# Causal mask in 32-row blocks, maximum parts added unspread, loads by buffer, and five small steps moved off VectorE

### What does this kernel compute?

```python
# L0: causal self attention (a=0), cross attention (a=1), MLP
def _mha(x, kv, Wq, Wk, Wv, mask, causal):
    Q, K, V = (einsum('bsd,hdk->bhsk', ...) * mask[:, None] for ...)   # 16 heads of 16
    energy = einsum('bhsk,bhtk->bhst', Q, K)
    lengths = jnp.sum(energy[:, :, 0, :] != 0, axis=-1)
    energy = jnp.where(cols >= lengths, -jnp.inf, energy)
    if causal: energy = jnp.where(cols[None, :] > cols[:, None], -jnp.inf, energy)
    return softmax(energy / sqrt(dk)) @ V * mask
mask0 = 1 - all(x == 0, axis=2)
x1 = layernorm(x + _mha(x, x, ..., mask0, causal=True))
mask1 = 1 - all(x1 == 0, axis=2)
x2 = layernorm(x1 + _mha(x1, context, ..., mask1, causal=False))
z = relu(x2 @ fc1_w.T + fc1_b) * mask0
x = layernorm(x2 + (z @ fc2_w.T + fc2_b) * mask0)
# L1 (a=2): rmsnorm, grouped-query attention with rotary embedding, + mask, o; rmsnorm, silu MLP
h = rmsnorm(x, ln1_w); kv = rmsnorm(context, ln1_w)
x = x + softmax(rope(h@Wq) @ rope(kv@Wk).T / 8 + mask) @ (kv@Wv) @ Wo
x = x + silu(rmsnorm(x, ln2_w) @ Wgate) * (rmsnorm(x, ln2_w) @ Wup) @ Wdown
# L2 (a=3): layer norms, Q = q @ Wq + bq, ..., softmax, x + out @ Wo + bo
# L3 (a=4): Q = x @ Wq + bq, ..., scores * (0.5*mask + 0.5), clip to +-50, softmax, layer norm
```

### What does the change do?

- The causal mask leaves VectorE. Two bfloat16 tables of four blocks, made by GpSimd at the start, are added in PSUM by 16 products of 32 rows and 128 columns, in `nat` and in `flip` of attention 0. `soft` of attention 0 becomes the same reduction as that of attentions 1 and 3.
- The maxima are written where the high half of each float32 word is the bfloat16 part, so two of four operations of `parts` go. `spread` becomes a copy of 128x128; `shift` picks the parts by 16 products of 128 columns instead of 4 of 512, and the penalty is added in `flip` by 4 products of 512 columns.
- The masked queries of stages 3 and 4 go to ScalarE (four activations in place of two VectorE operations), as do the rms scaling, the values copy of stage 2, and the zero-row test (absolute value with sum; GpSimd compares it). The count of the length rides on the comparison; the product of 1/denominator and the row mask is joined with the normalization.
- SyncE has an order of its own, in which each buffer is loaded when its last reader has gone.
- All the orders and BANKS are new. Before, sequences 0 to 2 ran ahead and 3 followed; now 0 to 3 go closer together, and 4 to 7 after them.

```diff
@@ orders (cut) @@
+    "SP":
+        "ctx.0.0.0 ctx.0.0.1 ctx.0.0.2 mask1.0.0.0 ctx.0.0.3 mask1.0.0.1 mask1.0.0.2 mask1.0.0.3 x_in.0.0.0 xT.0.0.0 "
...
@@ by_query @@
+                if a == 0:
+                    causal_blocks(before_key)
...
+            def causal_blocks(mask):
+
+                once(pe, sem("picked"), 1)
+                once(pe, sem("causal"), 2 * R)
+                for r in range(R):
+                    cols = slice(32 * r, 32 * r + 32)
+                    for u in range(U):
+                        out = scores_ps[:, u, :].rearrange("p (k s) -> p k s", k=HU)[:, :, cols]
+                        same = ident_b[rows_of(u), rows_of(u)].unsqueeze(1).to_broadcast([32, HU, 32])
+                        nc.tensor.matmul(out, mask[rows_of(u), r, :], same, start=False, stop=False,
+                                         skip_group_check=True)
@@ flip @@
+                if a < 2:
+                    for u in range(U):
+                        nc.tensor.matmul(scores_ps[:, u, :], pen[rows_of(u), b % G, :],
+                                         pick[rows_of(u), :, :].rearrange("p k s -> p (k s)"), start=True, stop=False,
+                                         skip_group_check=True)
                 if a == 0:
-                    once(pe, sem("picked"), 1)
-                    for u in range(U):
-                        nc.tensor.matmul(scores_ps[:, u, :].rearrange("p (k s) -> p k s", k=HU), causal_b[:, :],
-                                         ident_b[:, :].unsqueeze(1).to_broadcast([P, HU, P]), start=True, stop=False,
-                                         skip_group_check=True)
+                    causal_blocks(after_query)
@@ shift @@
-                pe.wait_ge(sem("spread"), SHIFTED[a, b] + 1)
-                for u in range(U):
-                    lhsT = pen[rows_of(u), b % G, :] if a < 2 else plain_ones[rows_of(u), :]
-                    last = nc.tensor.matmul(scores_ps[:, u, :], lhsT,
-                                            shifts[rows_of(u), :, :].rearrange("p k s -> p (k s)"),
-                                            start=False, stop=True, skip_group_check=True)
+                read_out(pe, f"l{a}", b)
+                for k in range(HU):
+                    for u in range(U):
+                        last = nc.tensor.matmul(scores_ps[:, u, k * S:(k + 1) * S], pick[rows_of(u), k, :],
+                                                lifted[rows_of(u), :], start=False, stop=True,
+                                                skip_group_check=True)
@@ heads_out (ScalarE) @@
+                    if a < 2:
+                        ins = nc.scalar.activation(qT[:, g, :, e, :], ps, ACT.Identity, scale=scale)
+                    else:
+                        for c in range(C):
+                            ins = nc.scalar.activation(qT[:, g, c, e, :], ps[:, c, :], ACT.Identity, scale=scale,
+                                                       bias=head_bias[:, a - 3, c, e:e + 1])
@@ scalar_program @@
+                elif name == "rows_in":
...
+                    nc.scalar.activation(zn[:, g, :], (xs if a else x_in)[:, g, :], ACT.Abs,
+                                         accum_out=total[:, a, g:g + 1]).then_inc(sem(f"total{a}"), 1)
+                elif name == "rms_norm":
...
+                    nc.scalar.activation(zn[:, g, :], xs[:, g, :], ACT.Copy, scale=rstd[:, g, 0:1])\
+                        .then_inc(sem(signal), 1)
+                elif name == "kv2":
+                    ps = take(act, "kv2", b)
+                    nc.scalar.activation(v64[:, g, :, :], ps[:, D:2 * D].rearrange("p (g d) -> p g d", g=NKV),
+                                         ACT.Copy).then_inc(sem("v64"), 1)
@@ three_parts, spread_parts (VectorE) @@
-                link(nc.vector.tensor_copy(parts[:, :, 0:HU], top[:, :, :]))
-                link(nc.vector.tensor_tensor(left[:, :, :], top[:, :, :], parts[:, :, 0:HU], ALU.subtract))
-                link(nc.vector.tensor_copy(parts[:, :, HU:2 * HU], left[:, :, :]))
-                nc.vector.tensor_tensor(parts[:, :, 2 * HU:3 * HU], left[:, :, :], parts[:, :, HU:2 * HU],
-                                        ALU.subtract).then_inc(sem("parted"), 1)
+                link(nc.vector.tensor_tensor(left, top, high[:, :, 0:HU], ALU.subtract))
+                nc.vector.tensor_tensor(last_part, left, high[:, :, HU:2 * HU], ALU.subtract)\
+                    .then_inc(sem("parted"), 1)
...
-                release(nc.vector.tensor_tensor(
-                    shifts[:, :, :], ps[:, 0:P].unsqueeze(1).to_broadcast([P, HU, S]),
-                    const("spread").unsqueeze(2).to_broadcast([P, HU, S]), ALU.mult), f"l{a}", b)
-                read_out(dve, f"l{a}", b)
-                nc.vector.nop().then_inc(sem("spread"), 1)
+                release(nc.vector.tensor_copy(lifted[:, :], ps[:, 0:P]), f"l{a}", b)
@@ SyncE @@
-                for name, a, b, u in PE_ORDER:
+                for name, a, b, u in order("SP"):
...
+                    elif name == "ctx":
+                        once(sp, sem("ctx_ln"), b + 1)
+                        sp.dma_start(ctx[:, g, :], ctx_d[after]).then_inc(loaded("ctx", after)[0], 16)
```

More of the change, by code:

```diff
@@ L55 @@
 COLS = ["fc1b", "rms1", "rms2", "bq3", "bk3", "bv3", "gq", "betaq", "gkv", "betakv", "bq4", "bk4", "bv4"]
-CONSTS = [("headq", PAIR), ("bd", 8), ("pick", 4), ("spread", 4), ("ones", 1), ("empty", 1), ("base", 1), ("unused", 1),
-          ("expo", 2), ("iota", 128), ("ident", 128), ("causal", 128), ("cosq", 128), ("sinq", 256), ("cosk", 128),
+CONSTS = [("headq", PAIR), ("bd", 8), ("pick", 4), ("row", 4), ("empty", 1), ("base", 1), ("unused", 1),
+          ("expo", 2), ("iota", 128), ("ident", 128), ("cosq", 128), ("sinq", 256), ("cosk", 128),
           ("sink", 256)]
@@ L81 @@
     "PE":
[51 rows of a table removed]
-    "ACT":
[42 rows of a table removed]
-    "DVE":
[65 rows of a table removed]
-    "POOL":
[21 rows of a table removed]
[51 rows of a table added]
+    "ACT":
[49 rows of a table added]
+    "DVE":
[59 rows of a table added]
+    "POOL":
[26 rows of a table added]
 }
 BANKS = (
-    "0010010200202022201321222231232332132322131122132312021203211323223113232123210210101001201201012132"
-    "3213131321213013010323321312301322321002010123120021202102321031020232302020230323230112010121201120"
-    "3110210002203023302030230023200101010310030132230232321031021201210220202010232101012312321233210131"
-    "21323213120303023223012120303103131001013131301320030323230321012010101001022021021021"
+    "0010010102201222201020220221321102103002323322301331300130310310303130120131213023121123132023032323"
+    "2301203101032323121232321213100201012121010220101231302311301032320302323023010103101131232123121202"
+    "3323033023230230300330322302220202030030320133031033031231212132112121123203230332132123012120210303"
+    "13010300303122120303013131130031310110303120213200202131321313202232302030233030201031"
 )
@@ L351, in build @@
         kbias = sb("kbias", [P, 2, C])
+        head_bias = sb("head_bias", [P, 2, C, PAIR])
         vbias = sb("vbias", [P, 2, C])
@@ L388, in build @@
         negmax = sb("negmax", [P, 4, HU])
-        top = sb("top", [P, U, HU])
-        left = sb("left", [P, U, HU])
-        parts = sb("parts", [P, U, 32], bf16)
-        shifts = sb("shifts", [P, HU, S], bf16)
-        plain_ones = sb("plain_ones", [P, S], bf16)
+        words = sb("words", [P, U, 32])
+        lifted = sb("lifted", [P, S], bf16)
         ident_b = sb("ident_b", [P, P], bf16)
-        causal_b = sb("causal_b", [P, P], bf16)
-        absmax = sb("absmax", [P, G])
+        after_query = sb("after_query", [P, R, P], bf16)
+        before_key = sb("before_key", [P, R, P], bf16)
+        total = sb("total", [P, 2, G])
         live = sb("live", [P, 2, G])
@@ L407, in build @@
         rden = sb("rden", [P, G, H])
-        rdenm = sb("rdenm", [P, G, H])
         q0 = sb("q0", [P, 2, Q0])
@@ L420, in build @@
         gen_ps = es.enter_context(nc.psum_tensor("gen_ps", [P, N_GEN, 512], fp32))
+        top, left, last_part = (words[:, :, HU * t:HU * t + HU] for t in range(3))
+        high = words[:, :, :].bitcast(bf16).rearrange("p u (w half) -> p u w half", half=2)[:, :, :, 1]
         names = {}
@@ L656, in transposed_scores @@
                             qT[rows_of(u), g, c, :, :].rearrange("p e s -> p (e s)"),
-                            start=(c == 0 and a != 0), stop=alone, skip_group_check=True)
+                            start=(c == 0 and a > 1), stop=alone, skip_group_check=True)
                 return last
@@ L680, in lift @@
                 ps = begin(f"l{a}", b)
-                end(nc.tensor.matmul(ps[:, 0:P], parts[:, :, :].rearrange("p u r -> p (u r)"), ident_b[:, :],
+                end(nc.tensor.matmul(ps[:, 0:P], high.rearrange("p u w -> p (u w)"), ident_b[:, :],
                                      start=True, stop=True), f"l{a}", b)
             def shift(a, b):
```

(150 more changed lines are left out.)

### What did one profiled run look like?

One profiled execution on the slowest core, in us unless ns is written; L12 is line 12 of the kernel. 1 busy time (PEld: TensorE's weight loads), 2 busy tenths in 40 slices (PEclk: granted clock), 3 DMA queues, 4 the chain that ended last, 5 costly groups with the idle time before them and its releaser, 6 DMA issues.

```text
span 571.4 us, 14406 instructions; the slowest of 8 cores (566.9 to 571.4 us)
## 1 busy us (share of the span) xinstructions
PE 518.2 (91%) x5736; PEld 423.7 (74%) x5736; DVE 399.4 (70%) x1476; ACT 247.9 (43%) x706; POOL 158.1 (28%) x305
## 2 busy tenths in 40 slices
PE   4978787979999999999999689889999999999975
PEld 3756566758987888876977567768887899798743
DVE  0898879886465566797896769878654556555777
ACT  2411434357363315493334244554565324524442
POOL 1011312577150202340022214347533023300101
PEclk9988989999999999999999699989999999999988
DMA  8994000000001011000002000000000000000000
GB/s 206 334 341 149 2 2 2 3 1 1 3 5 30 1 33 52 12 2 15 16 2 47 2 10 3 2 2 15 2 2 1 1 1 2 2 1 2 2 11 28
DMA packets 9987, 19.23 MB, mean 34 GB/s; under 512 B 960, under 2 KB 8768, under 8 KB 9024
## 3 DMA queue, kind: packets, MB, share of 16 engines
q1 hardware_dynamic: 9920, 18.31, 10.8%
HBM read 17.26 MB, written 1.05 MB: 32 GB/s over the span
## 4 chain that ended last, share of the span: by engine, by line
PE 77%; DVE 12%; ACT 4%; issue 2%; DMA 2%; POOL 2%; SPq 0%; DVEq 0%
PE gen_ps L552 46%; PE gen_ps L544 7%; PE scores_ps L654 6%; PE gen_ps L707 5%; PE scores_ps L644 4%; PE scores_ps L640 2%; PE gen_ps L719 2%; ACT prob L852 2%; DVE scores_ps L1098 2%; DMA w_sb<-weights_dram 1%; PE scores_ps L689 1%; PE scores_ps L672 1%; POOL prob L978 1%; DVE probT L1108 1%; PE scores_ps L632 1%
## 5 line engine op out<-in xcount | busy, mean ns | idle before, releaser
L552 PE MATMUL gen_ps<-actT,w_sb 128*128 128x128 f32 x1344 | 172.0, 282 | 9.5 <-DMA w_sb<-weights_dram 7.2
L552 PEld LDWEIGHTS gen_ps<-actT,w_sb 128*128 128x128 f32 x1344 | 160.6, 194 | 23.1 <-ACT actT L821 8.5
L916 POOL TENSOR_TENSOR rstd<-ve,consts 128x1 f32<-128x1 f32 x56 | 32.2, 575 | 162.5 <-DVE ve L1070 110.9
L845 ACT ACTIVATE probT<-scores_ps 128x512 f32<-128x512 f32 x96 | 51.1, 606 | 48.9 <-PE scores_ps L689 48.9
L552 PE MATMUL gen_ps<-w_sb,actT 128*128 128x256 f32 x224 | 60.6, 394 | 2.3 <-ACT actT L821 1.4
L552 PE MATMUL gen_ps<-w_sb,wide 128*128 128x256 f32 x264 | 60.7, 383 | 0.1
L978 POOL TENSOR_SCALAR prob<-prob,rden 128x128 f32<-128x128 f32 x128 | 46.5, 382 | 48.7 <-DVE rden L1220 48.7
L552 PEld LDWEIGHTS gen_ps<-w_sb,wide 128*128 128x128 f32 x264 | 48.8, 190 | 7.8 <-DVE wide L1290 0.7
L852 ACT ACTIVATE prob<-prob,negmax 128x128 f32<-128x128 f32 x128 | 49.5, 391 | 10.6 <-DVE negmax L1098 10.4
L821 ACT ACTIVATE wide<-gen_ps 128x512 f32<-128x512 f32 x48 | 28.7, 597 | 52.4 <-PE gen_ps L707 48.5
L1112 DVE TENSOR_REDUCE top<-scores_ps 128x4 f32<-128x512 f32 x64 | 40.7, 682 | 12.3 <-PE scores_ps L644 12.2
(11 more groups left out here) (132 smaller groups left out, 817.9 us busy)
## 6 DMA issues: line engine op xcount, KB each, us to landing
w_sb<-weights_dram SPq DMA_DIRECT2D x2, 2048.0 KB, 29.7
w_sb<-weights_dram SPq DMA_DIRECT2D x2, 1024.0 KB, 31.8
w_sb<-weights_dram SPq DMA_DIRECT2D x1, 1536.0 KB, 19.6
rows_sb<-rows_dram SPq DMA_DIRECT2D x1, 1408.0 KB, 15.7
w_sb<-weights_dram SPq DMA_DIRECT2D x1, 1280.0 KB, 12.9
out_dram<-res SPq DMA_DIRECT2D x8, 128.0 KB, 1.7
w_sb<-weights_dram SPq DMA_DIRECT2D x3, 256.0 KB, 5.3
actT<-xT_dram SPq DMA_DIRECT2D x5, 128.0 KB, 2.5
```

What stands on the lines that cost most here:

```text
L552: last = nc.tensor.matmul(ps, lhsT(c), rhs(c), start=(c == 0), stop=(c == chunks - 1))
L845: ins = nc.scalar.activation(probT[:, slot, u, :, :], scores_ps[:, u, :], ACT.Exp)
L916: nc.gpsimd.tensor_tensor(dst, src, const("expo")[:, 0:width], ALU.pow)\
```

### How fast was the old version?

| | before |
|---|---|
| time, median of 3 (us) | 573.95 (572.61 to 574.80) |
| profiled execution: time / span of slowest core (us) | 573.25 / 571.4 |
| busy: TensorE matmul, weight load (us) | 518.2, 423.7 |
| busy: VectorE, ScalarE, GpSimd (us) | 399.4, 247.9, 158.1 |
| mean granted clock of the cores | 0.963 to 0.978 |
| chain that ended last: PE, DVE, ACT | 77%, 12%, 4% |
| VectorE, masked queries L1016 | 32 x 477 ns, 13.9 us |
| VectorE, parts L1124 and L1126; spread L1135 | 4.2 and 4.2; 16.5 us |
| VectorE, zero rows L1006 (two groups), L1008; rdenm L1059 | 3.4, 3.3, 2.5; 3.7 us |
| VectorE, rms scaling L1271; values copy L1160; count L1043 | 5.7; 3.4; 4.6 us |
| ScalarE, square with sum L904 / 128x128 with bias L832 | 416 + 188 ns / 367 ns each |
| VectorE, copy of 128x128 elements (L1202) | 226 ns |

### Faster or slower?

The edit saved 5.3% of the run time.

| | before | after |
|---|---|---|
| time, median (us) | 574.17 | 543.90 |
| ratio of after to before | | 0.9473 (0.9447 to 0.9499) |
| span of the slowest core, profiled execution (us) | 571.4 | 541.8 |
| busy: TensorE matmul, VectorE, ScalarE, GpSimd (us) | 518.2, 399.4, 247.9, 158.1 | 507.0, 334.0, 287.1, 170.1 |
| span less TensorE's busy time (us) | 53.2 | 34.8 |

The kernel is 5.3% faster. Of the 29.6 us by which the span fell, 18.4 us are idle time of TensorE and 11.2 us its busy time, although it has 576 matmuls more.

The account below looks back on a forecast made before the run. TensorE was taken as the bound, its matmuls busy 518.2 of 571.4 us. With 16 us of idle time and 4 us of clock pace back, less 5 us of added products, 15 us would go: 559 us, range 546 to 573.

Parts of the forecast that it names:

- TensorE bounds the kernel: Whole kernel: TensorE's matmuls busy 518.2 of 571.4 us; 19.3 us idle from 30 to 130 us, 12.4 from 300 to 400.
- Half of that idle time comes back: Attentions 0 and 1: of 32 us idle on TensorE, 16 us return as VectorE's wait chain shortens by a fifth.
- About 88 us leave VectorE: VectorE: causal maxima 28.9 us less, masked queries 13.9, spread 11.1, zero rows 9.2, parts 8.4, and smaller pieces.
- Five us more of TensorE, four back from its clock: TensorE: block and penalty products, less 9.1 us of causal ones, add 5 us; denser work returns 4 us of clock.
- the rival: Attention stages: four sequences meet, TensorE waits for ScalarE's query step and banks, near 580 us; slower by over 0.5%: 0.11.
- The tail: End of the kernel: a tail of 30 us, expected to stay unchanged.
- The 40 us or so that the prediction gave ScalarE: ScalarE: gains some 40 us of work and stays below 300 us busy.

### Why was the prediction wrong?

The prediction said 559 us (546 to 573), faster with a chance of 0.80. The measured time is 543.9 us: the direction was right, the gain twice the forecast, and the range too high by 2 us.

**Where the 15 us that are missing went.** The forecast was 16 us less idle time of TensorE and 1 us more busy time (5 us of products added, 4 us given back by the clock). The span moved by 18.4 us of idle time and 11.2 us of busy time, both less. So 12.2 of the missing us are the term for TensorE's busy time, and 2.4 are the idle time. Both terms were worked out from the operations alone, and the new orders, half of the change, had no term but a risk.

**The main cause.** The gain comes from the two halves of the change together, and from neither alone. All the new operations in the orders of before: 1.0% slower (578.2 us). The new orders with the operations of before: slower too (604.9 us, with up to six cores at a granted clock near 0.92; 580.0 against 570.0 us, 1.8%, between cores at the same clock of 0.972 to 0.975). Both: 5.3% faster. The new orders let four sequences go through attentions 0 and 1 in close step: all four have left attention 1 at 108 us, where before three had left it at 96 us and the fourth at 191 us. With the old operations VectorE is then busy 86 of 100 us from 30 to 130 us, and its maxima, parts and spread are TensorE's longest waits within the work (20.9 us). Shorter work of VectorE alone is of little use to an order in which TensorE itself comes to the fourth sequence 95 us later. With both, TensorE is idle 34.8 us instead of 53.2 us.

**TensorE bounds the kernel, and the stretches of attentions 0 and 1, 30 to 130 and 300 to 400 us, leave room.** Right. Its idle time there fell from 19.3 to 7.9 us and from 12.4 to 7.2 us, 16.6 us in all, though the stretches hold more work now (1391 matmuls against 1032 in the first). The prediction had 16 us.

**Half of that idle time comes back, since all of VectorE's wait chain gets shorter.** The size was nearly met, which is luck, as the reason failed. With only the shorter operations that stay on their engines, in the old orders, VectorE was busy 37.7 us less and TensorE's idle time fell by 4.1 us, the time by 0.7%. The prediction took a wait put down to VectorE as time that VectorE's speed could give back, with the order fixed. There the wait for VectorE's penalty fell from 5.7 to 3.1 us, and the one beside it, for ScalarE's exponential, rose from 4.5 to 6.1 us: with the order fixed, the next engine ended the wait.

**About 88 us leave VectorE** (its terms add up to 88.9). Mis-sized: 65.4 us left (399.4 to 334.0). The largest error is the causal mask, taken as 32.5 + 18.2 us against 21.8 us, so 28.9 us; with that mask alone put back VectorE was busy 12.1 us more. The records of the masked maxima and those of their accumulator reads (the small instruction that fetches the maximum) overlap in time. A timeline of VectorE in that run (start, us, instruction) shows it:

```profile
42.70 0.14 DVE L1138 DVE_READ_ACCUMULATOR2_ANT words<- 128x1 f32 x1
42.70 0.33 DVE L1138 CUSTOM_DVE_ANT_0 scores_ps<-scores_ps,consts 128x128 f32<-128x128 f32 x1
42.95 0.14 DVE L1138 DVE_READ_ACCUMULATOR2_ANT words<- 128x1 f32 x1
42.95 0.33 DVE L1138 CUSTOM_DVE_ANT_0 scores_ps<-scores_ps,consts 128x128 f32<-128x128 f32 x1
```

A pair starts every 0.25 us, so 128 pairs take 32 us, and the busy times of the two groups must not be added. The reductions also follow each other closer than their records say, four in 2.48 us, so 32 take 19.8 us and not 21.8: a difference of 12 us, as measured.

**Five us more of TensorE, four back from its clock.** This is the term that failed most. The new products were priced well (4.6 us), and so was the clock: the mean granted clock rose from 0.969 to 0.978, which is, as an estimate, 17.7 us of lost pace before (0.031 of 571.4) and 11.9 us after (0.022 of 541.8), 5.8 us less. But TensorE's busy time fell by 11.2 us. The prediction took busy time as an amount of work that the order doesn't touch. It isn't: among cores at a clock of 0.978 or 0.979 the same 6312 matmuls are busy 515.7 and 517.3 us in the old orders and 506.6 to 507.1 us in the new. What makes it shorter is open: between a core of either, no group of products differs by more than 1.7 us. The new orders don't do this by themselves: with the old operations the busy time was 517.7 us at a clock of 0.967, against 518.2 us at 0.969 before. The Trainium skill, "Perfetto Trace Analysis", section "Identifying the Most-Contended Engine", says that matmul busy time is no good measure of how close TensorE is to its limit; these runs agree, by 9 to 11 us for equal instructions at equal clock.

**Four sequences in closer step meet, TensorE waits for ScalarE's longer query step and for banks, and the time ends near 580 us.** This was the rival. The new orders do cost time with the old operations (580.0 us at a clock of 0.972 to 0.975), but that the numbers are so near is luck: TensorE's longest waits were there for VectorE, and in the changed kernel its waits for those longer query steps come to 0.4 us. What failed is to judge the orders apart from the operations, as a risk only: they were the other half of the gain.

**The tail** was taken as unchanged, and is: in the last 31.4 us before TensorE was idle 10.4 us, in the last 31.8 us after 9.5 us.

### What carries over to other kernels?

Where every engine follows a fixed order, price an operation and the order together. In this kernel the shorter operations paid only with an order that brings other work into the time that they free, and the denser order paid only once the engine that it loads had been relieved. Ask of a wait what would end it next if the engine that it waits for were instant. Don't add the busy times of two groups that belong to one instruction and its accumulator read; take the time from one start to the next out of the timeline. And undo each half alone before naming a cause.

### What did the runs show of the hardware?

- A masked maximum over 128x128 elements in PSUM with its accumulator read: records of 328 and 142 ns, but one pair per 250 ns; the reduction of 128x512 takes 682 ns in the record and 620 ns per piece in a row (2.48 us for four). So the maximum with a mask folded in takes VectorE 1.6 times as long as the plain one (1.0 against 0.62 us for 512 columns), not 2.8 times as the records would have it.
- An activation of 128x128 with a bias and a scale that both come from memory takes 463 ns, where one with a bias alone takes 370 ns; two in a row take 0.81 us, so they overlap. The 40 us or so that the prediction gave ScalarE came out at 39.2 us. The Trainium skill, "ScalarE: Activation LUTs", section "What ACT_TABLE_LOAD costs", says that each operand of one value per partition adds some 93 ns; the two groups agree, 93 ns apart. The groups, from the kernel after:

```profile
L892 ACT ACTIVATE wide<-gen_ps,head_bias,consts 128x128 f32<-128x128 f32 x64 | 24.1, 463 | 3.8 <-PE gen_ps L559 3.8
L854 ACT ACTIVATE plainT<-gen_ps,kbias 128x128 f32<-128x128 f32 x32 | 10.1, 370 | 11.3 <-PE gen_ps L559 11.3
```

- The Trainium skill, "Perfetto Trace Analysis", section "Optimization Strategy", says that interleaving stretches with different limits may help. No run here tests this by itself. What was measured is that four sequences in the same attentions together paid with VectorE relieved (543.9 against 578.2 us in the old orders) and cost time without it (580.0 against 570.0 us at the same clock).

Left open: what the new banks and the loads by buffer are worth by themselves. No run has the new orders with the loads tied to TensorE's order or with the old banks.
